# Dealing a group's tokens to the partitions as j*128+p instead of 4p+j

**Profile.** The page is one execution under the profiler, slowest core; times in us unless marked ns, Lnnn a source line. Parts: engine busy times, 40 slices in busy tenths (PEclk is TensorE's granted clock), DMA queues, the critical chain, the costliest instruction groups (busy, mean ns, idle before and its releaser), DMA issues.

```text
span 77.6 us, 1208 instructions
## 1 busy us (share of the span) xinstructions
PE 64.5 (83%) x370; PEld 52.3 (67%) x370; DVE 61.1 (79%) x170; ACT 52.6 (68%) x99; POOL 25.4 (33%) x46
## 2 busy tenths in 40 slices
PE   2998999799999979598599799991799999999200
PEld 2966983468548948294576498990799998999100
DVE  0449962999999999999479999999398519958860
ACT  6039459999979978707999996906649932991300
POOL 4060991000000000991440000793623400767730
PEclk9999999999999999999999999999999999999975
DMA  1899990000000000000000000000000030004222
GB/s 6 220 263 359 325 270 12 0 0 0 0 4 0 0 0 8 0 0 4 0 0 0 0 0 0 8 0 0 0 0 0 0 135 0 8 0 159 104 76 71
DMA packets 4198, 3.95 MB, mean 51 GB/s; under 512 B 736, under 2 KB 3168, under 8 KB 4192
## 3 DMA queue, kind: packets, MB, share of 16 engines
q1 hardware_dynamic: 4192, 3.87, 16.4%
HBM read 2.82 MB, written 1.05 MB: 50 GB/s over the span
## 4 chain that ended last, share of the span: by engine, by line
PE 35%; DVE 32%; POOL 11%; ACT 10%; issue 8%; POOLq 1%; DVEq 0%; ACTq 0%
PE rows L650 12%; DVE s L812 6%; DVE gated L822 5%; PE wide L666 5%; DVE s L803 4%; POOL rstd L295 3%; POOL minus_m L300 3%; ACT x L414 3%; DVE hT_lo L754 3%; PE wide L553 3%; DVE stats L828 3%; PE wide L640 2%; PE wide L638 2%; ACT lam L371 2%; PE wide L554 2%
## 5 line engine op out<-in xcount | busy, mean ns | idle before, releaser
L300 POOL TENSOR_SCALAR minus_m<-mv 128x4 f32<-128x4 f32 (+1 forms) x6 | 3.4, 562 | 38.4 <-DVE mv L831 38.4
L650 PEld LDWEIGHTS rows<-bw2T,hid 128*128 128x128 f32 x128 | 14.9, 192 | 0.3
L650 PE MATMUL rows<-bw2T,hid 128*128 128x128 f32 x128 | 15.0, 275 | 0.0
L371 ACT ACTIVATE hid<-wide,b_sb,alpha 128x512 f32<-128x512 f32 x16 | 11.5, 775 | 3.5 <-PE wide L640 3.5
L812 DVE TENSOR_TENSOR_SCAN s<-lam,s 128x256 f32<-128x256 f32 x16 | 10.2, 681 | 0.0
L553 PE MATMUL wide<-hT_hi,win_lo 128*128 128x512 f32 (+1 forms) x20 | 9.1, 455 | 0.3 <-ACT hT_hi L365 0.3
L616 PE MATMUL rows<-wout_sb,gated 128*128 128x128 f32 x64 | 8.0, 278 | 1.4 <-DVE gated L822 1.4
L616 PEld LDWEIGHTS rows<-wout_sb,gated 128*128 128x128 f32 x64 | 7.5, 192 | 2.3 <-DVE gated L822 2.2
L295 POOL TENSOR_TENSOR rstd<-vare,minus_half 128x4 f32<-128x4 f32 (+1 forms) x9 | 8.8, 983 | 0.8
L554 PE MATMUL wide<-hT_hi,win_hi 128*128 128x512 f32 (+1 forms) x20 | 8.0, 400 | 0.0
L414 ACT ACTIVATE x<-v,shift,rstd 128x128 f32<-128x128 f32 x10 | 4.3, 487 | 5.5 <-POOL shift L308 5.5
(11 more groups left out here) (76 smaller groups left out, 125.8 us busy)
## 6 DMA issues: line engine op xcount, KB each, us to landing
x_sb<-in_x SPq DMA_DIRECT2D x3, 256.0 KB, 4.1
w_sb<-in_w SPq DMA_DIRECT2D x2, 256.0 KB, 5.6
out_y<-y SPq DMA_DIRECT2D x2, 256.0 KB, 2.0
out_y<-y SPq DMA_DIRECT2D x4, 128.0 KB, 1.7
x_sb<-in_x SPq DMA_DIRECT2D x2, 128.0 KB, 2.2
win_sb<-in_W_inT SPq DMA_DIRECT2D x1, 256.0 KB, 3.5
wdt_sb<-in_W_dtT SPq DMA_DIRECT2D x1, 256.0 KB, 4.3
w2T_sb<-in_w2T SPq DMA_DIRECT2D x1, 256.0 KB, 5.1
```

Of the source, the lines that this page charges most:

```text
L371: nc.scalar.activation(dst, wide[i % BANKS][:], func, **more).then_inc(chunk_taken, 1)
L650: last = nc.tensor.matmul(rows[n % ROW_BANKS][:, j - a], hid[:, g % 2, c, j * P:(j + 1) * P], bw2T[:, c], start=(c == 0), stop=(c == HC - 1))
```

**Starting point.**

| What | Value |
|---|---|
| span of the profiled execution | 77.6 us |
| TensorE matmuls busy | 64.5 us (83%) |
| VectorE busy | 61.1 us (79%) |
| ScalarE busy | 52.6 us (68%) |
| GpSimd busy | 25.4 us (33%) |
| chain that ended last, by engine | TensorE 35%, VectorE 32%, GpSimd 11%, ScalarE 10%, issue 8% |
| DMA, GB/s in the first seven slices of 1.94 us | 6, 220, 263, 359, 325, 270, 12 |
| DMA packets | 4198; under 512 B 736, under 2 KB 3168, under 8 KB 4192 |

**Task.**

```python
h = x * rsqrt(mean(x * x, -1) + 1e-5) * w_norm
u, z = split(einsum('bkd,ed->bke', h, W_in))      # 256 features each
u = silu(u)
lam = sigmoid(einsum('bki,ji->bkj', u, W_dt) + b_dt)
s[t] = lam[t] * s[t-1] + (1 - lam[t]) * u[t]      # along the 256 tokens of a sequence
y = einsum('bki,di->bkd', s * silu(z), W_out)
x = layernorm(x + (x + y))
# ffn: bw = mean(abs(w), 1) * sign(w)
out = gelu(x @ bw1.T + b1) @ bw2.T + b2
x = layernorm(x + out)
```

**Patch.** The tokens of a group are dealt to the partitions as tile j, partition p = token j*128+p. A tile is then 128 consecutive tokens, and the transposed tile is 128 consecutive columns in the order of time. The copies into `hT_hi` and `hT_lo`, the half products of group 0 and `gate_out` read and write consecutive elements. In DRAM a partition's share of a group is four rows of 512 B, 64 KB apart, where it was one run of 2 KB; the loads of `x` and the stores of the output change with it. Nothing else is changed, nor the order of the operations.

```diff
-    def in_time(hT, half=None):
-        tiles = hT.rearrange("d (p j) -> d j p", j=J)
-        return tiles if half is None else tiles[:, half * JH:(half + 1) * JH]
+    HALF = JH * P
+    def of_half(hT, half):
+        return hT[:, half * HALF:(half + 1) * HALF]
...
-        x_dram = x.rearrange("(g p j) d -> g p j d", p=P, j=J)
-        out_dram = out.rearrange("(g p j) d -> g p j d", p=P, j=J)
+        x_dram = x.rearrange("(g j p) d -> g p j d", p=P, j=J)
+        out_dram = out.rearrange("(g j p) d -> g p j d", p=P, j=J)
...
-                nc.scalar.activation(in_time(hT_hi[:, g % 2]), turn[:].rearrange("d (j p) -> d j p", j=J),
-                                     ACT.Copy, scale=wnorm_sb[:, 0:1]).then_inc(hThi_ready, 1)
+                nc.scalar.activation(hT_hi[:, g % 2], turn[:], ACT.Copy, scale=wnorm_sb[:, 0:1]).then_inc(hThi_ready, 1)
...
-                    at = slice(half * JH, (half + 1) * JH)
-                    dst, h = (a.rearrange("d (p j) -> d p j", j=J)[:, :, at] for a in (dst, h))
+                    dst, h = of_half(dst, half), of_half(h, half)
...
-                nc.vector.scalar_tensor_tensor(out=in_time(hT_lo[:, g % 2]),
-                                               in0=turn[:].rearrange("d (j p) -> d j p", j=J),
-                                               scalar=wnorm_sb[:, 0:1], in1=in_time(hT_hi[:, g % 2].bitcast(F32)),
+                nc.vector.scalar_tensor_tensor(out=hT_lo[:, g % 2], in0=turn[:],
+                                               scalar=wnorm_sb[:, 0:1], in1=hT_hi[:, g % 2].bitcast(F32),
...
-                at = "d c (p j) -> d c p j"
-                nc.vector.tensor_tensor(gated[:, g % 2].rearrange("d c j p -> d c p j"), s[:, g % 2].rearrange(at, j=J),
-                                        z[:, g].rearrange(at, j=J), ALU.mult).then_inc(gated_ready, 1)
+                nc.vector.tensor_tensor(gated[:, g % 2].rearrange("d c j p -> d c (j p)"), s[:, g % 2], z[:, g],
+                                        ALU.mult).then_inc(gated_ready, 1)
```

More of the change, by code:

```diff
@@ L358, in norm_weight @@
                     act.wait_ge(chunk_ready, read_last("uz", g - 2))
-                nc.scalar.activation(in_time(hT_hi[:, g % 2]), turn[:].rearrange("d (j p) -> d j p", j=J),
-                                     ACT.Copy, scale=wnorm_sb[:, 0:1]).then_inc(hThi_ready, 1)
+                nc.scalar.activation(hT_hi[:, g % 2], turn[:], ACT.Copy, scale=wnorm_sb[:, 0:1]).then_inc(hThi_ready, 1)
             def norm_weight_first(half):
                 act.wait_ge([xT_first_ready, xT_ready][half], 1)
-                nc.scalar.activation(in_time(hT_hi[:, 0], half), turn_first[half].rearrange("d (j p) -> d j p", j=JH),
-                                     ACT.Copy, scale=wnorm_sb[:, 0:1]).then_inc([hThi_first_ready, hThi_ready][half], 1)
+                nc.scalar.activation(of_half(hT_hi[:, 0], half), turn_first[half], ACT.Copy, scale=wnorm_sb[:, 0:1]).then_inc([hThi_first_ready, hThi_ready][half], 1)
             def take(key, dst, func, **more):
@@ L761, in norm_weight_low_first @@
                 dve.wait_ge([hThi_first_ready, hThi_ready][half], 1)
-                nc.vector.scalar_tensor_tensor(out=in_time(hT_lo[:, 0], half),
-                                               in0=turn_first[half].rearrange("d (j p) -> d j p", j=JH),
-                                               scalar=wnorm_sb[:, 0:1], in1=in_time(hT_hi[:, 0].bitcast(F32), half),
+                nc.vector.scalar_tensor_tensor(out=of_half(hT_lo[:, 0], half), in0=turn_first[half],
+                                               scalar=wnorm_sb[:, 0:1], in1=of_half(hT_hi[:, 0].bitcast(F32), half),
                                                op0=ALU.mult, op1=ALU.subtract
```

**Estimate beforehand.** No single engine bounds the kernel: a chain across four engines until about 53 us, then TensorE to 70.4 us and a VectorE tail. Savings of 4.8 us, of which 2.8 us reaches the end, give 76.3 us, range 74.6 to 78.2.

**After the run.** The kernel now needs 6.1% less time.

The kernel after takes 74.45 us (74.24 to 75.08) against 79.25 us for the kernel before, run beside it: the ratio is 0.939, with a 95% interval from 0.934 to 0.944. That is 4.8 us less. The forecast was 76.3 us, with a range from 74.6 to 78.2 us, so the direction was right and the gain was larger than the range allowed. One of the four executions of before took 81.48 us and is left out of the ratio; in the runs further down before was still more uneven, and so those are judged by their traces first and by their times second. The profile of after is of its slowest execution (75.08 us, span 73.2 us; the other three spans are 72.3 to 72.5 us).

A forecast was written before the change was run, and what follows sets the result against it.

The forecast's parts named there:

- The step that failed most: Gates on the chain: two counted, each about 0.55 us shorter at step one (2 x 0.55 us).
- The small packets: Loads of x in runs of 512 B instead of 2 KB: about 0.4 us more per load, some 1.5 us in all.
- the forecast's own terms: Savings on the chain: half products 1.8 us, hT_hi copies 0.3 + 0.6, hT_lo copies 2 x 0.48, gates 2 x 0.55.
- given back: Part of the 4.8 us not arriving: dearer x loads, ScalarE waiting for b_dt until about 11 us; 2.8 us reaches the end.
- the early part: Loads to first layer norm; rival: packets delay x and b_dt 3 us or more, about 79.8 us; chance of slower 0.08.

**Why the forecast had the direction right and the gain too small.**

**What made the kernel faster.** Take the start of minus_m of group 0, GpSimd's first operation of the first layer norm, as a mark (31.16 us before, 28.72 us after). Of the 4.5 us by which the last normalisation starts earlier, 2.07 us come from three gates behind the mark (0.67, 0.76 and 0.63 us), and 2.44 us from the part ahead of it: the copies into hT_hi and hT_lo, the half products of group 0 and group 0's gate, less what the smaller packets of x cost. These are from the trace of the slowest execution of after, 75.08 us; a second trace of the same kernel, of 74.15 us, has 2.08 and 3.30 us. Two experiments separate the parts. With the four gates alone at step one (on consecutive elements) the kernel took 76.60 us, and the part behind the mark shrank from 43.54 to 41.48 us, just as in the kernel after (41.47). With the copies and half products alone the kernel took 76.04 to 77.90 us, and that part stayed at 43.52 us, while the mark itself came 2.8 to 3.2 us earlier.

**The step that failed most: two gates counted where four are on the path.** The forecast took the chain of waits by its names. It found two gates of 1.9 us there, groups 0 and 2, and credited 1.1 us. The chain also had a minus_m of 1.79 us and a shift of 1.57 us on GpSimd. The forecast put nothing down for them. Each works on four elements per partition; the same minus_m takes 0.23 us for the next group, where VectorE is idle. In both cases the long one starts 0.2 to 0.4 us into a gate on VectorE and ends with it. So these are the gates of groups 1 and 3, under another name. With only these two gates at step one, and nothing else changed, the kernel took 78.10 us: minus_m fell to 1.12 and shift to 0.94 us, and the part behind the mark shrank by 1.32 us. That is 1.3 of the 1.85 us between the forecast of 76.3 us and the measured 74.45 us. The Trainium skill, page "SBUF — State Buffer", section "Who interferes with whom", says that a VectorE instruction with two inputs in SBUF contends with a GpSimd instruction that reads SBUF. The gate is of that kind, and this trace agrees with it: 1.79 us beside a gate of 1.97 us, 1.12 us beside one of 1.19, 0.23 us without one. It doesn't bear the sentence out for every such instruction: the scan of the recurrence has both its inputs, lam and s, in SBUF as well, and a shift that ran during two scans (35.11 us, within 34.60 to 35.86) took 0.20 us, as long as the one at 68.16 us with VectorE idle.

**The gate was sized a little short.** It was put at 1.37 us, twice an operation of 512 elements (684 ns). One operation of 1,024 took 1.21 us; so part of an operation's time seems not to be spent on elements, and one operation spends it once. That is 0.77 us per gate instead of 0.55, some 0.2 us more on each one on the path. With the two gates under GpSimd's name, the part behind the mark was put at 0.55 us where it gave 2.07; that is 1.5 of the 1.85 us, and the rest lies ahead of the mark.

**The small packets were priced too high.** The forecast took 1.5 us for the four loads of x, from two slices of the page of before: 359 GB/s in the best, 270 in one of mixed sizes. That slice runs from 9.7 to 11.6 us, and the loads end inside it. Cut by whole microseconds, the windows of before (us, busy by engine, granted clock, DMA share, and last GB/s) show it:

```profile
9.00:10.00 1.00, 1.00 (x6) 0.88 (x5) 1.00 (x8) 0.21 (x2) 1.00 (x1) 1.00 1.08 329
10.00:11.00 1.00, 1.00 (x6) 0.88 (x5) 0.88 (x5) 1.00 (x2) 0.88 (x2) 1.00 1.09 329
11.00:12.00 1.00, 1.00 (x8) 0.86 (x7) 0.09 (x1) 0.26 (x2) 0.95 (x1) 1.00 0.38 105
```

From 9 to 11 us it was 329 GB/s; the 105 of the last window are an emptied queue. In the kernel after the mark follows b_dt, the bias that ScalarE waits for, by 18.51 us in each of three traces (one of them with long loads), so the price is what b_dt comes later. With the loads of x alone put back to long runs the kernel after took 73.84 us, against 74.45 and 74.26 us in the two comparisons of the kernel after: 0.4 to 0.6 us. The forecast let b_dt wait until about 11 us. It was ready at 9.07 us with long loads in that kernel, and at 9.35 and 10.21 us in two traces with short ones; four other kernels with long loads had it anywhere from 8.54 to 9.44 us. So the price is about half a microsecond by the medians and 0.3 to 1.1 us by the traces. It varies from one execution to the next, and no trace shows the 1.5 us.

**What was right.** The half products run at 0.12 us instead of 0.23, as forecast, and a good part of that ends at the wait for b_dt, also as forecast: the first silu started at 10.32 us in one trace and at 9.46 us in the other, against 10.00 us before. When the half products alone were made strided again, group 1's transposes came 1.80 us later, but the kernel took only 0.90 us more. Ahead of the mark the forecast's own terms come to 4.2 us, less 2.0 us given back: 2.2 us. The trace of after has 2.44 us, and a second trace of the same kernel 3.30 us (27.86 against 31.16). So the early part, about which the forecast was most in doubt, came out low by 0.2 to 1.1 us. That the first trace is so near is in part luck: b_dt came late in it, and the other executions of that comparison had spans shorter by 0.7 to 0.9 us. The last store was a little dearer, as forecast: from the start of the last normalisation to the end of the span it took 2.9 us before and 3.0 us after.

**What stays open.** How the early gain divides isn't settled. Copies and half products together moved the mark by 2.8 to 3.2 us, with b_dt 0.6 us earlier than in the trace of before. The half products alone were worth 0.90 us with the copies already changed, but since the mark then follows b_dt, the savings can't be added up one by one. How much of b_dt's lateness is the packets and how much the execution isn't settled either, nor was it tried what loading b_dt earlier gives.

**What to carry to other kernels.**

An operation on the chain that takes several times as long as the same operation elsewhere in the trace isn't costed by its own line: look what runs on the other engines while it lasts, and whether it ends with one of them. Here two GpSimd operations of about 0.2 us were VectorE gates of 1.97 us, and a change to the gate was worth about as much through them as through the rows that bear its name. And before a rate is read from a slice of the page, check that the transfers last through the whole slice.

**What the runs showed of the hardware.**

- A GpSimd operation on 128x4 elements that starts during a VectorE product of two SBUF tensors ends with that product: 1.79 us with a gate of 1.97 us, 1.12 us with one of 1.19 us, 0.23 us with VectorE idle. During VectorE's scans, whose two inputs are in SBUF too, such an operation took 0.20 us.
- A product of 256 columns that reads and writes pairs of columns four apart kept TensorE 0.23 us, as long as one of 512 consecutive columns, at a granted clock of 1.00 (the upper level, 2.4 GHz); with consecutive columns it was 0.12 us. Reads and writes were strided together, so these runs don't tell which of them costs it.
- With the loads of x in rows of 512 B, all loads together moved 297 to 316 GB/s between 8 and 10 us (three traces), and with runs of 2 KB 329 to 350 GB/s (five traces): a loss of about a tenth, where a quarter had been forecast.
- In the kernel after, GpSimd's first operation of the first layer norm started 18.51 us behind the arrival of a load of 1 KB, b_dt, in three traces in which ScalarE took that up at 9.07 (with long loads of x), 9.35 and 10.21 us.
